# A Mamba, MoE and attention kernel on one core: where the later stages' weights are loaded and multiplied

**Trace summary.** The page is one execution under the profiler, slowest core; times in us unless marked ns, Lnnn a source line. Parts: engine busy times, 40 slices in busy tenths (PEclk is TensorE's granted clock), DMA queues, the critical chain, the costliest instruction groups (busy, mean ns, idle before and its releaser), DMA issues.

```text
span 2195.0 us, 32025 instructions
## 1 busy us (share of the span) xinstructions
PE 2023.1 (92%) x10812; PEld 840.8 (38%) x10812; DVE 1725.2 (79%) x3483; ACT 1487.4 (68%) x2004; POOL 315.0 (14%) x370
## 2 busy tenths in 40 slices
PE   5748887999999999999999999999999999999995
PEld 2224443333333333444444444444444444443331
DVE  5855887788888878887777787788777788878884
ACT  3743552666666677777777777777777777776664
POOL 1100211000000011111111111111111111113213
PEclk9976886999999999999999999999999999999998
DMA  3001224233333366566666656656655566665530
GB/s 104 19 24 48 93 83 110 49 74 71 73 74 74 81 113 114 110 110 110 110 110 110 110 109 109 110 104 111 101 110 105 107 109 108 110 108 100 95 58 25
DMA packets 137899, 200.25 MB, mean 91 GB/s; under 512 B 20290, under 2 KB 55770, under 8 KB 137178
## 3 DMA queue, kind: packets, MB, share of 16 engines
q1 hardware_dynamic: 137742, 198.25, 46.7%
HBM read 75.45 MB, written 23.73 MB: 45 GB/s over the span
## 4 chain that ended last, share of the span: by engine, by line
PE 81%; DVE 12%; issue 4%; ACT 1%; DMA 1%; POOL 0%; DVEq 0%; POOLq 0%; SPq 0%; ACTq 0%
PE bank_s L1052 27%; PE bank_o L1102 22%; PE bank_x L1087 6%; DVE nm L1431 4%; PE bank_m L1115 3%; PE bank_x L1038 3%; PE bank_x L1017 3%; PE bank_x L1025 2%; PE bank_m L1135 2%; PE bank_x L1004 2%; PE bank_x L1161 2%; PE bank_s L955 2%; PE bank_m L1125 1%; PE bank_m L1074 1%; DVE big L1312 1%
## 5 line engine op out<-in xcount | busy, mean ns | idle before, releaser
L1431 DVE TENSOR_REDUCE nm<-bank_s 128x1 f32<-128x512 f32 x2012 | 1311.7, 684 | 335.2 <-PE bank_s L1052 334.1
L842 ACT ACTIVATE big<-bank_x 128x1024 f32<-128x1024 f32 x1024 | 1048.6, 1025 | 479.2 <-PE bank_x L1087 452.1
L1052 PE MATMUL bank_s<-kst,qst 62*128 62x512 f32 x2012 | 813.1, 463 | 41.2 <-DVE nm L1431 37.8
L1087 PE MATMUL bank_x<-qst,kst 64*128 64x512 f32 x2048 | 749.3, 447 | 1.6 <-ACT big L842 1.6
L1052 PEld LDWEIGHTS bank_s<-kst,qst 62*128 62x128 f32 x2012 | 348.8, 185 | 666.1 <-DVE nm L1431 580.9
L1102 PE MATMUL bank_o<-big,at 128*32 128x512 f32 x4096 | 554.7, 614 | 2.2 <-ACT big L842 2.0
L1087 PEld LDWEIGHTS bank_x<-qst,kst 64*128 64x128 f32 x2048 | 304.0, 186 | 10.5 <-issue 6.0
L626 POOL CAST at<-at 128x512 fp32r<-128x512 f32 x112 | 68.3, 610 | 1265.5 <-ACT at L773 1035.5
L628 POOL TENSOR_TENSOR at<-at 128x512 fp32r<-128x512 f32 x112 | 143.5, 1281 | 10.0
L1102 PEld LDWEIGHTS bank_o<-big,at 128*32 128x32 f32 x4096 | 81.1, 108 | 152.6 <-issue 148.6
L850 ACT ACTIVATE big<-bank_x,big 128x128 f32<-128x128 f32 x256 | 68.9, 377 | 28.0 <-DVE big L1468 15.8
(11 more groups left out here) (160 smaller groups left out, 1524.3 us busy)
## 6 DMA issues: line engine op xcount, KB each, us to landing
at<-nodes_d SPq DMA_DIRECT2D x144, 256.0 KB, 5.8
kst<-at SPq DMA_DIRECT2D x288, 128.0 KB
qst<-at SPq DMA_DIRECT2D x288, 128.0 KB
nodes_d<-big SPq DMA_DIRECT2D x48, 256.0 KB, 3.0
at<-w_d SPq DMA_DIRECT2D x48, 193.0 KB, 5.9
at<-x2T_d SPq DMA_DIRECT2D x32, 256.0 KB, 4.6
kst<-at SPq DMA_DIRECT2D x128, 64.0 KB
qst<-at SPq DMA_DIRECT2D x128, 64.0 KB
```

The costliest lines, as they stand in the source:

```text
L842: act.activation(PT[:, kp, h, :, :], ring.take()[0].rearrange("p (c n) -> p c n", c=2), ACT.Exp, scale=x.c.scale).then_inc(S["c_ex"], 1)
L1052: pe.matmul(bank_s[:, n % 2, :], qst[rows, x.r, h, t * P:(t + 1) * P], kst[rows, x.r, h, :], start=True, stop=True).then_inc(S["c_s_ps"], 1)
L1087: mm = pe.matmul(sec(to, j), kst[rows, x.r, h, kc_ * P:(kc_ + 1) * P], qst[rows, x.r, h, :], start=True, stop=True)
L1431: dve.tensor_reduce(nm[:, k, at_n:at_n + 1], bank_s[:, n % 2, :], AX.X, ALU.max, negate=True).then_inc(S["c_red"], 1)
```

**Old kernel.**

| what | us |
|---|---|
| time, median of three runs (2197.19 to 2199.01) | 2198.59 |
| the profiled execution's own time | 2196.76 |
| its span | 2195.0 |
| TensorE busy | 2023.1 (92%) |
| VectorE busy | 1725.2 (79%) |
| ScalarE busy | 1487.4 (68%) |
| SyncE issues the nine other weights and the pack, one after the other | 12.82 to 17.43 |
| ScalarE's first instruction starts | 7.93 |
| ScalarE's eviction of the first hT (line 723) starts | 13.75 |
| VectorE ends the last `rl` of stage A (line 1373) | 139.43 |
| load of one batch's states (`big<-hs_d`), median from issue to landing | 1.7 |

**Computes.**

```python
def attn0(x):                      # selective scan
    h = layernorm(x); xs, gate = split(h @ W_in)
    xs = silu(conv1d(xs) + conv_b)
    delta = mean(softplus(xs @ Wd + bd), -1)
    h[t] = exp(delta[t] * A) * h[t-1] + (xs[t] @ B.T) * delta[t]      # over 512 steps
    return x + ((h @ C.T + D * xs) * silu(gate)) @ W_out
def ffn0(x):                       # 8 experts, top 1
    p = softmax(x @ router_w + router_b)
    return max(p) * (x @ expert_w[argmax(p)] + expert_b[argmax(p)])
def attn1(x): ...                  # 16 heads of 8
def ffn1(x):                       # 6 nodes in a graph, each an 8-head attention
    for c in range(6):
        q = ew[c,0] * (nodes[in_q] @ We[eq] + be[eq])
        k = ew[c,1] * (nodes[in_k] @ We[ek] + be[ek])
        v = ew[c,2] * (nodes[in_v] @ We[ev] + be[ev])
        nodes[c] = act_w[c] * mha(q, k, v, Wq[c], Wk[c], Wv[c], Wo[c]) + q
    return layernorm(nodes[5]) * ln_g + ln_b
x = layernorm(x + f(x))            # for each of the four
```

**Change tried.** The nine other weights and the pack are no longer issued by SyncE but by ScalarE, as soon as the first weights have landed and ahead of its first activation. TensorE's twelve 128x128 weight products move into stage A's last pass, ahead of the last mean and B products; the twelve one-column products stay behind stage A. VectorE's work of packing is cut in three: what needs only the pack goes ahead of the last softplus of stage A (line 1351), the scalings of products go between that and the scan, and only the copy of the bias stays behind the scan.

```diff
--- before.py
+++ after.py
@@ -364,9 +364,7 @@
         def _(sp):
             first_weights = ((cv[:, :, :], a["cv"]), (gb[:, :], a["gb"]), (w_in[:, :], a["w_in"]), (wd[:, :, :], a["wd"]),
                              (bmt[:, :, :], a["bmt"]), (w_out[:, :, :], a["w_out"]), (alog[:, :], a["alog"]))
-            other_weights = ((cmt[:, :], a["cmt"]), (rw[:, :], a["rw"]), (rb[:, :], a["rb"]), (xw[:, :], a["xw"]), (xb[:, :], a["xb"]),
-                             (wc[:, 0:2, :], a["wckq"]), (wc[:, 2, :], a["wcv"]), (lngb[:, 0, :], a["lng"]), (lngb[:, 1, :], a["lnb"]))
-            assert (len(first_weights), len(other_weights)) == (N_W, N_W2)
+            assert len(first_weights) == N_W
 
             def weights(group, done):
                 for dst, src in group:
@@ -393,9 +391,6 @@
                     sp.dma_start(xt, tokens(a["x"], b)).then_inc(S["a_x"], 16)
                 if isinstance(b, int) and b == 0:
                     weights(first_weights, s_w)
-                if isinstance(b, int) and b == 1:
-                    weights(other_weights, s_w2)
-                    sp.dma_start(pk_sb, a["pk"].rearrange("c p n -> p c n")).then_inc(S["p_in"], 16)
                 b = b - 3
                 if batch(b):
                     when((S["a_mb_ev"], b + 2))
@@ -708,7 +703,13 @@
         @block.scalar
         def _(act):
 
+            other_weights = ((cmt[:, :], a["cmt"]), (rw[:, :], a["rw"]), (rb[:, :], a["rb"]), (xw[:, :], a["xw"]), (xb[:, :], a["xb"]),
+                             (wc[:, 0:2, :], a["wckq"]), (wc[:, 2, :], a["wcv"]), (lngb[:, 0, :], a["lng"]), (lngb[:, 1, :], a["lnb"]))
+            assert len(other_weights) == N_W2
             act.wait_ge(s_w, 16 * N_W)
+            for to, of in other_weights:
+                act.dma_start(to, of).then_inc(s_w2, 16)
+            act.dma_start(pk_sb, a["pk"].rearrange("c p n -> p c n")).then_inc(S["p_in"], 16)
             act.wait_ge(s_c, 7 + NE)
             act.activation(aneg[:, 0:1], alog[:, :], ACT.Exp).then_inc(S["r_A"], 1)
             act.wait_ge(S["r_A"], 1)
@@ -939,6 +940,13 @@
                     for j in range(2 * NH):
                         mm = pe.matmul(sec(bank_x[:, j // NH, :], j % NH), w_in[:, j * P:(j + 1) * P], hT, start=True, stop=True)
                     mm.then_inc(S["a_win_ps"], 1)
+                if isinstance(b, int) and b == NB + 1:
+                    pe.wait_ge(S["p_in"], 16)
+                    pe.wait_ge(S["a_g_ev"], NB + 1)
+                    for c in range(NODES):
+                        pe.matmul(bx0[:, c * P:(c + 1) * P], wv(c, "WeKT"), wv(c, "WkP"), start=True, stop=True)
+                        mm = pe.matmul(bx1[:, c * P:(c + 1) * P], wv(c, "WeVT"), wv(c, "Wv"), start=True, stop=True)
+                    mm.then_inc(S["p_mm"], 1)
                 if batch(b2):
 
                     now(pe, "a_sp", b2)
@@ -958,13 +966,9 @@
             staged(pe, body, 3)
 
 
-            pe.wait_ge(S["p_in"], 16)
             pe.wait_ge(s_w2, 16 * N_W2)
-            pe.wait_ge(S["a_g_ev"], NB + 1)
             pe.wait_ge(S["a_z_ev"], NH * NB + 1)
             for c in range(NODES):
-                pe.matmul(bx0[:, c * P:(c + 1) * P], wv(c, "WeKT"), wv(c, "WkP"), start=True, stop=True)
-                pe.matmul(bx1[:, c * P:(c + 1) * P], wv(c, "WeVT"), wv(c, "Wv"), start=True, stop=True)
                 pe.matmul(bank_s[:, 0, c:c + 1], wv(c, "WkP"), vec(c, 1), start=True, stop=True)
                 mm = pe.matmul(bank_s[:, 0, NODES + c:NODES + c + 1], wv(c, "Wv"), vec(c, 2), start=True, stop=True)
             mm.then_inc(S["p_mm"], 1)
@@ -1340,6 +1344,14 @@
             def body(b):
 
                 b0, b1, b2 = b - 1, b - 2, b - 3
+                if isinstance(b, int) and b == NB + 2:
+                    dve.wait_ge(S["p_in"], 16)
+                    for c in range(NODES):
+                        po = po_sb[:, c, :]
+                        dve.tensor_scalar(po[:, 0:P], wv(c, "WeQ"), vec(c, 3), None, ALU.mult)
+                        dve.tensor_copy(po[:, P:2 * P], wv(c, "WqP"))
+                        dve.tensor_scalar(po[:, 3 * P:3 * P + 1], vec(c, 0), vec(c, 3), None, ALU.mult)
+                        dve.tensor_scalar(po[:, WA + P:WA + 2 * P], wv(c, "Wo"), vec(c, 6), None, ALU.mult)
                 if batch(b1):
 
                     now(dve, "a_xs_ev", b1)
@@ -1389,6 +1401,17 @@
             staged(dve, body, 4)
 
 
+            dve.wait_ge(S["p_mm"], 1)
+            for c in range(NODES):
+                po = po_sb[:, c, :]
+                dve.tensor_scalar(po[:, 2 * P:3 * P], bx0[:, c * P:(c + 1) * P], vec(c, 4), None, ALU.mult)
+                dve.tensor_scalar(po[:, WA:WA + P], bx1[:, c * P:(c + 1) * P], vec(c, 5), None, ALU.mult)
+            dve.wait_ge(S["p_mm"], 2)
+            for c in range(NODES):
+                dve.tensor_scalar(po_sb[:, c, 3 * P + 1:WA], bank_s[:, 0, c:c + 1], vec(c, 4), None, ALU.mult)
+                i = dve.tensor_scalar(bv_sb[:, c:c + 1], bank_s[:, 0, NODES + c:NODES + c + 1], vec(c, 5), None, ALU.mult)
+            i.then_inc(S["p_ev"], 1)
+
             dve.wait_ge(S["r_in"], 16)
             dve.tensor_tensor(hT, db[:, 1, :], db[:, 0, :], ALU.mult).then_inc(S["r_bx"], 1)
             dve.wait_ge(S["r_dA"], 1)
@@ -1396,20 +1419,7 @@
             dve.tensor_tensor_scan(hs, hn, hT, 0.0, ALU.mult, ALU.add).then_inc(S["r_hs"], 1)
 
 
-            dve.wait_ge(S["p_mm"], 1)
-            dve.wait_ge(s_w2, 16 * N_W2)
-            for c in range(NODES):
-                po = po_sb[:, c, :]
-                dve.tensor_scalar(po[:, 0:P], wv(c, "WeQ"), vec(c, 3), None, ALU.mult)
-                dve.tensor_copy(po[:, P:2 * P], wv(c, "WqP"))
-                dve.tensor_scalar(po[:, 2 * P:3 * P], bx0[:, c * P:(c + 1) * P], vec(c, 4), None, ALU.mult)
-                dve.tensor_scalar(po[:, 3 * P:3 * P + 1], vec(c, 0), vec(c, 3), None, ALU.mult)
-                dve.tensor_scalar(po[:, 3 * P + 1:WA], bank_s[:, 0, c:c + 1], vec(c, 4), None, ALU.mult)
-                dve.tensor_scalar(po[:, WA:WA + P], bx1[:, c * P:(c + 1) * P], vec(c, 5), None, ALU.mult)
-                dve.tensor_scalar(bv_sb[:, c:c + 1], bank_s[:, 0, NODES + c:NODES + c + 1], vec(c, 5), None, ALU.mult)
-                i = dve.tensor_scalar(po[:, WA + P:WA + 2 * P], wv(c, "Wo"), vec(c, 6), None, ALU.mult)
-            i.then_inc(S["p_ev"], 1)
-            dve.wait_ge(S["p_mm"], 2)
+            dve.wait_ge(S["p_mm"], 3)
             dve.tensor_copy(po_sb[:, :, WN - 1], bank_o[:, 0:NODES]).then_inc(S["p_ev"], 1)
 
 
```

**Estimate beforehand.** The prediction took VectorE's packing, then TensorE's bias products, to hold back stage B, with a tensor-bound remainder behind. Its sum was 2198.6 - 7.4 + 0.5 = 2191.7 us, range 2188.5 to 2196.0.

**After the run.** The kernel needs nearly the same time, 0.27% less.

The kernel takes 2194.26 us in the median of 20 runs (2188.69 to 2200.71) against 2199.43 us before (20 runs, 2194.64 to 2204.59); the medians differ by 5.2 us. The ratio, formed from all runs, is 0.9973, with a 95% interval of 0.9965 to 0.9981, or 5.9 us less (4.2 to 7.7). The profiled execution took 2195.0 us, with a span of 2193.2 us. Single executions of one kernel lie up to 12 us apart, so one span says little here; places within the first 170 us say more.

A forecast was written before the change was run, and what follows sets the result against it.

The forecast's parts named there:

- The gain of 7.4 us: Between scan and stage B: packing and bias products leave the path, so the first product starts near 161.5 instead of 168.91 us.
- The gaps: VectorE's idle 4.58 us before the last softplus and 10.47 us before the scan's input each take half the packing.
- The loads: Stage A: the second batch's x shares DMA engines with the pack; VectorE has 3.49 us slack; 0.5 us loss.
- the way to no gain: Stage A: second and third batches' loads both crawl beside the pack; two VectorE waits of about 4 us, 2199 us total.
- The rest of the kernel: Behind stage B's first product: the tensor-bound remainder shifts as a whole, with no term of its own in the sum.

**Why the prediction was right, and which term was off.**

**The main cause.** The kernel became faster because VectorE's packing and TensorE's twelve bias products no longer stand between the scan and stage B. From the first work on the scan's input to TensorE's first product of stage B it took 13.20 us before and 5.83 us after. Across six kernels that interval follows this one thing: 13.20 and 13.21 us where the work stays behind the scan, 5.83 to 5.88 us where it is moved away, and 8.60 us where 24 of VectorE's operations were put back behind the scan, with the bias products waiting for them. The other half of the change, the loads' move, gave nothing of this: without it the kernel took 2190.07 us, 4.2 less than the 2194.26 of the whole change.

**The gain of 7.4 us.** The prediction took the time at which the states could land (161.5 us) from that at which the product that needs them started (168.91 us). The 7.37 us measured in the traces are this number. The step held because it asked what would end the wait instead, the 3.7 us of storing and loading the states, and did not count all of the 11 us of moved work as gained. With the moved work alone the kernel took 2190.07 us against 2199.09, a ratio of 0.9960 (0.9947 to 0.9972), or 6.2 to 11.7 us less, which holds the 7.4.

**The gaps.** The prediction let half of the packing fit into VectorE's idle 4.58 us ahead of the last softplus of stage A and half into its 10.47 us ahead of the scan's input. That was right: the first gap ends with 0.69 us unused and still on ScalarE's signal, the second with 2.55 us unused.

**The loads: the term that was mis-sized.** The prediction put 0.5 us on the second batch's x sharing the DMA engines with the 2.7 MB pack, against 3.49 us of slack in VectorE's wait. That load took 9.99 us instead of 2.66, so VectorE's first gate operation on the W_in products started 3.74 us late, at 26.25 instead of 22.51. The slack was read rightly (9.99 - 2.66 - 3.49 = 3.84); the load's length was not. This was the first half of the way to no gain that the prediction had named, both batches' loads crawling beside the pack; its second half did not come, as the third batch's x, for which VectorE had idled 0.66 us before, was no longer waited for, and 2.99 us were left. Of these, 1.7 came back at once: the products with Wd took 3.70 us instead of 5.40, as TensorE came straight from other products and its granted clock was 1.00 (2.4 GHz) over them instead of 0.69 after 4.30 us of idle time. The Trainium skill's page "TensorE: Matmul & The Clock Gate" (Part 1) says that the array's clock is throttled by default and that activity releases it; these two stretches agree. The low clock fell on the W_in products ahead of them instead (6.49 us at 0.56, 3.67 us before), where VectorE's work hid it. What is left is 1.3 us behind the Wd products and 1.41 us at the scan's input, in place of the 0.5 us. The prediction had counted on neither of the two returns; that the late load cost 1.4 us and not 3.7 was luck.

**The rest of the kernel: a term that the sum did not have.** The prediction let everything behind stage B's first product shift as a whole. In the traces stage B gave 1.1 us back: its thirtieth sum over the experts came 169.0 to 169.1 us after the first product in the three kernels with all the work moved, and 167.9 to 168.0 us in the two with none moved. The difference arose about 60 us into the stage, where TensorE was busy throughout but at a granted clock of 0.50 to 0.53 instead of 0.78. Why it was lower there is open: with half of the packing put back, the clock there was 0.69 and the thirtieth sum came at 167.2 us, so it does not simply grow with the work moved.

By the terms of the traces before and after the sum is 2199.4 - 7.4 + 1.4 + 1.1 = 2194.5 us, against a median of 2194.26. The forecast of 2191.7 also started 0.8 us too low, from a median of three runs, 2198.59, which 20 runs put at 2199.43.

**That it is the pack.** With ScalarE's issue of the pack alone put off to 21.2 us, all else as in the change, the wait for that x fell from 10.0 to 3.1 us and the kernel took 2189.90 us, 4.4 us less than with the whole change. With the loads moved and the work left in place it took 2202.66 us, 1.0017 of before (1.0004 to 1.0030). The Trainium skill's page "DMA: Bandwidth & Descriptors" (Queues, rings and completion order) has each DMA engine take turns between the queues that have work for it, packet by packet; the trace agrees that the two queues share the engines, whose busy share was 0.97 to 1.04 from 14 to 20 us, but the small load got no early finish from it: it was in at 22.38, and the pack, issued at 11.36 with 10.8 us to landing, at about 22.2.

**What stays open.** How much the loads' move costs in all. Two pairs of traces that differ by it alone have the scan's input 0.60 us later (156.31 against 155.71, the work left in place) and 2.67 us later (157.12 against 154.45, the work moved), so the 1.41 us are one reading of several. The medians of the kernels with and without it lie 3.6 to 4.4 us apart (2202.66 against 2199.09, 2194.26 against 2190.07 and 2189.90), with intervals of several us. The spread goes with the clock: an execution is as a rule the longer the lower its mean granted clock, among 31 of the kernel before from 2193.68 us at 0.958 to 2205.90 us at 0.951. Fitted to all runs with a recorded clock, with one slope for the six kernels, this is 1.4 us for each thousandth of the clock. By this estimate, at equal clock and give or take 1 us, the loads' move costs 1.3 us, with the work moved as without, the whole change gains 4.3 us and the moved work alone 5.6. Why the clock came out differently from run to run, and whether the change moves it, was not tried. The time from the first product of stage B to the end was 2026.1, 2027.5 and 2029.8 us in the traces of the kernels with all or half of the packing behind the scan and 2030.3 to 2030.9 us in the three with all of it moved; beyond the 1.1 us in stage B that is too few traces to tell.

**What to carry to other kernels.**

Work that stands in program order between a transfer and its first reader is worth only what it exceeds the transfer by: here about 11.2 us of packing and bias products, of which the 3.8 us of the states' way through memory hid a part, so that 7.4 us came off. Look for idle stretches of the same engines ahead of the transfer, and move the work there. A large load moved to another queue no longer blocks what stood behind it, but slows what runs beside it; issue it when no small load is being waited for.

**What the runs showed of the hardware.**

- A load of 256 KB on SyncE's queue took 9.9 to 10.2 us in the three traces in which one of 2.7 MB had been issued on ScalarE's queue about 1 us before it, and 2.7 to 3.1 us in the three others. Behind the same 2.7 MB on one queue, issued 2 us after it, a load of 256 KB took 10.21 and 8.6 us: here a queue of its own gained the small load nothing.
- Where the lower clock falls can matter more than that it falls: eight Wd products took 5.40 us in the two traces in which TensorE had been idle ahead of them (4.30 and 3.55 us), and 3.70 us in the four in which the W_in products (6.01 to 6.71 us there, 3.67 us in the other two) ended at most 0.51 us before them. Idle time alone does not settle it: after the same 2.94 us of idle time the W_in products took 3.67 us in two traces and 6.71 us, at a granted clock of 0.54, in a third.
- The time of one execution went with its mean granted clock, which lay between 0.951 and 0.959: about 1.4 us for a thousandth, by a fit to the runs of six kernels, in a kernel in which TensorE is busy for 92% of the span.
